# Three attentions and a gated layer: work reordered across engines, layer norms and filler rewritten

**Profile.** How to read it: one execution, slowest core, us unless ns; L and a number is a source line. 1 busy time by engine, 2 the same in 40 slices (tenths; PEclk the granted TensorE clock), 3 DMA queues, 4 the chain that set the end, 5 groups by cost and what they waited for, 6 DMA issues and landing times.

```text
span 76.1 us, 1730 instructions; the slowest of 8 cores (74.9 to 76.1 us)
## 1 busy us (share of the span) xinstructions
PE 68.9 (91%) x648; PEld 59.5 (78%) x648; DVE 32.5 (43%) x92; ACT 34.4 (45%) x141; POOL 15.4 (20%) x23
## 2 busy tenths in 40 slices
PE   4999869997989999996999998999989998999970
PEld 4998469967979998574999996998346997988960
DVE  2005797704620377989300073249557000460350
ACT  0602499520032339899037013127998638401700
POOL 7990000000200002559300020000554300020000
DMA  0899899999899999998500000000000000000001
GB/s 11 216 184 282 237 305 294 324 278 307 249 309 368 300 274 242 278 257 255 152 11 9 0 0 0 0 9 0 0 0 0 0 0 9 0 0 0 0 0 43
DMA packets 6713, 9.89 MB, mean 130 GB/s; under 512 B 721, under 2 KB 5041, under 8 KB 6706
## 3 DMA queue, kind: packets, MB, share of 16 engines
q1 hardware_dynamic: 6512, 9.60, 43.9%
q10 hardware_dynamic: 194, 0.20, 1.2%
HBM read 9.71 MB, written 0.08 MB: 129 GB/s over the span
## 4 chain that ended last, share of the span: by engine, by line
PE 76%; ACT 12%; DVE 6%; issue 2%; POOL 1%; DVEq 0%
PE bank L251 26%; PE bank L380 13%; ACT probs L562 11%; PE bank L261 9%; PE bank L298 7%; PE bank L330 6%; PE bank L286 4%; PE bank L309 3%; PE bank L412 2%; DVE nmax L669 2%; PE bank L392 2%; PE bank L541 2%; DVE ntail L755 2%; PE bank L268 1%; POOL probs L844 1%
## 5 line engine op out<-in xcount | busy, mean ns | idle before, releaser
L562 ACT ACTIVATE probs<-bank,nmax 128x77 f32<-128x77 f32 (+1 forms) x52 | 16.9, 368 | 4.5 <-DVE nmax L669 4.5
L844 POOL TENSOR_TENSOR probs<-probs,recip 128x512 f32<-128x512 f32 (+1 forms) x10 | 8.6, 869 | 22.4 <-DVE recip L688 22.4
L562 ACT ACTIVATION_READ_ACCUMULATOR probs<-bank,nmax 128x1 f32 x52 | 12.1, 233 | 0.0
L380 PE MATMUL bank<-nT,w 128*128 128x128 f32 x80 | 10.0, 280 | 0.0
L298 PE MATMUL bank<-second,probs 128*77 128x128 f32 (+1 forms) x60 | 8.6, 276 | 1.2 <-ACT probs L562 0.8
L298 PEld LDWEIGHTS bank<-second,probs 128*77 128x77 f32 (+1 forms) x60 | 6.9, 146 | 3.6 <-issue 3.2
L380 PEld LDWEIGHTS bank<-nT,w 128*128 128x128 f32 x80 | 9.2, 192 | 0.5
L669 DVE TENSOR_REDUCE nmax<-bank 128x4 f32<-128x308 f32 (+3 forms) x17 | 7.7, 495 | 3.2 <-PE bank L286 2.5
L261 PE MATMUL bank<-zeros 128*128 128x128 f32 x48 | 7.4, 315 | 1.1 <-DVE zeros L655 1.1
L261 PEld LDWEIGHTS bank<-zeros 128*128 128x128 f32 x48 | 6.9, 226 | 1.1 <-DVE zeros L655 1.1
L848 POOL TENSOR_TENSOR rstd<-ve,half 128x1 f32<-128x1 f32 x3 | 1.7, 551 | 28.7 <-DVE ve L742 28.7
(11 more groups left out here) (99 smaller groups left out, 96.9 us busy)
## 6 DMA issues: line engine op xcount, KB each, us to landing
w<-in_w SPq DMA_DIRECT2D x5, 640.0 KB, 8.3
wo<-in_wo SPq DMA_DIRECT2D x2, 800.0 KB, 12.6
wk<-in_wk SPq DMA_DIRECT2D x2, 640.0 KB, 8.8
wv<-in_wv SPq DMA_DIRECT2D x1, 1280.0 KB, 17.0
w<-in_w SPq DMA_DIRECT2D x1, 400.0 KB, 7.5
second<-in_second SPq DMA_DIRECT2D x1, 384.0 KB, 5.8
first_k<-in_first_k SPq DMA_DIRECT2D x2, 128.0 KB, 3.3
tails_qk<-in_tails SPq DMA_DIRECT2D x4, 64.0 KB, 5.9
```

The costliest lines, as they stand in the source:

```text
L380: return nc.tensor.matmul(dst[:, n * TOK:n * TOK + TOK], w1[:, w, col:col + 128], nT[:, :], start=False, stop=last)
L562: done = nc.scalar.activation(probs[:, g, c], bank("S", a, tile)[:, j * keys:j * keys + keys], ACT.Exp, bias=nmax[:, a, g, first + j:first ...
L844: nc.gpsimd.tensor_tensor(p, p, recip[:, a, g, :].unsqueeze(2).broadcast_to([128, 4, keys]), ALU.mult).then_inc(norm_done, 1)
```

**Timings so far.**

- time, median of 3: 77.81 us (77.64 to 79.1)
- profiled execution, span of the slowest core: 76.1 us (cores 74.9 to 76.1)
- TensorE matmul busy: 68.9 us, 91%
- VectorE, ScalarE, GpSimd busy: 32.5, 34.4, 15.4 us
- granted TensorE clock: 1.00 on all cores
- HBM read: 9.71 MB, mostly before 37 us

**Task.**

```
x0 = attention(x, ctx; 20 heads of 8) @ to_out + b + x     # its object, others and ip key sets are empty: 77 text keys only
n  = layer_norm(x0);  x1 = x0 + attention(n, n;   20 heads of 64) @ a1_wo + bo
n  = layer_norm(x1);  x2 = x1 + attention(n, ctx; 20 heads of 64) @ a2_wo + bo
n  = layer_norm(x2);  h = n @ w1 + b1;  a, gate = split(h)
out = (a * gelu(gate)) @ w2 + b2 + x2                      # w1: 160 x 1280, w2: 640 x 160
```

**Change tried.**

- Zero products: 6 at the start stay, the two sets of 4 in the first attention go, 10 after the cross-attention become 8. Context keys of the first part (now 6 blocks of 77 columns, before 5 of 96) stand partly where zero products stood.
- First attention: groups 1, 2 and 3 are subtracted by VectorE and take one exponential each (before 1 and 3); their sums are VectorE's.
- Residual and bias: the bias is added on VectorE (GpSimd for the first) from a copy broadcast by its load; the product of ones and bias is gone four times.
- Layer norm: epsilon is folded into a second, constant set of statistics, the centred rows are scaled on VectorE, and plain transposes follow, the tail's first.
- Self-attention: values in 3 tiles (before 4), the last group divided on VectorE, heads of the first pair ahead of the last turn.
- Cross-attention: half of the first tile of context values is computed in the norm's gap, scores start before the last query tile, one copy of values goes to ScalarE and two copies of turned tiles to VectorE. Its exponentials stay all on ScalarE.
- Feed-forward: each of the five linear blocks has a bank of its own.
- Loads: `second` is split, four small loads of `wo0_tail`, bias broadcast to 128 partitions, context keys' second part and all tails before the first projection weight.

```diff
-WARM_UP, WARM_TURNS, WARM_AFTER_A2 = 6, 4, 10
-SUBTRACTED = ((0, 1), (0, 3))
+WARM_UP, WARM_AFTER_A2 = 6, 8
+SUBTRACTED = ((0, 1), (0, 2), (0, 3))
+BY_VECTOR = ((1, 4),)
-K2_PARTS = (range(0, 5), range(5, MB))
+K2_PARTS = (range(0, 6), range(6, MB))
...
# loads (SyncE)
+            sp.dma_start(second[:, :], d["second"][:, 0:3 * DIM]).then_inc(ld_second, 16)
+            sp.dma_start(ident, d["second"][:, IDENT_AT:IDENT_AT + 128]).then_inc(ld_ident, 16)
             load_keys(0)
             sp.dma_start(x_in[:, :], d["x"]).then_inc(ld_x, 16)
+            sp.dma_start(bias[:, :, :].rearrange("p k n -> p (k n)"), d["bias"].unsqueeze(0).broadcast_to([128, 4 * DIM])).then_inc(ld_bias, 16)
+            for r in range(4):
+                sp.dma_start(wo0_tail[row_group(r), :], d["second"][0:TAIL, 3 * DIM:4 * DIM]).then_inc(ld_wo0_tail, 16)
             sp.dma_start(vectors[:, :], d["vectors"]).then_inc(ld_vectors, 16)
...
             load_keys(1)
...
+            for n, (col, width) in enumerate(VN):
+                load_tail(WV1, tails_1, n + 1, 512, col, width)
+            load_w1(WQ1)
+            load_w1(WK1)
             load_w1(WV1)
...
# first attention (TensorE)
             turn(0, 0)
             turn(0, 1)
-            pe.wait_ge(*is_drained("CKT"))
-            warm(WARM_TURNS, place[("CQT",)][0])
             turn(0, 2)
             turn(0, 3)
-            warm(WARM_TURNS, place[("CQT",)][0])
+            free("K2", 0)
+            pe.wait_ge(ld_wk2[0], 16)
+            context_keys(range(0, 2))
             turn(0, 4)
...
# residual (TensorE)
-                products(bank("OUT", k)[:, 0:DIM], [(ident, xb[:, k, :] if k else x_in[:, :]), (ones[:, :], bias[:, k * DIM:k * DIM + DIM])], True, False)
+                nc.tensor.matmul(bank("OUT", k)[:, 0:DIM], ident, xb[:, k, :], start=True, stop=False)
...
# layer norm (TensorE, VectorE)
-                products(bank("LTT", k)[:, 0:TOK], [(z[:, k, MAIN:], scaling[:, :])]).then_inc(*fills("LTT", k))
-                products(bank("LT", k)[:, 0:TOK], [(z[:, k, 0:MAIN], scaling[:, :])]).then_inc(*fills("LT", k))
+                nc.tensor.transpose(bank("LTT", k)[:, 0:TOK], z[:, k, MAIN:], ident).then_inc(*fills("LTT", k))
...
+                nc.tensor.transpose(bank("LT", k)[:, 0:TOK], z[:, k, 0:MAIN], ident).then_inc(*fills("LT", k))
...
-                nc.vector.tensor_scalar(ve[:, k, :], mv[:, k, 1:2], EPS, None, ALU.add).then_inc(stats_done, 1)
...
+                nc.vector.tensor_scalar(centred[:, k, MAIN:], x[:, MAIN:], mv[:, k, 0:1], None, ALU.subtract)
+                nc.vector.tensor_scalar(centred[:, k, 0:MAIN], x[:, 0:MAIN], mv[:, k, 0:1], None, ALU.subtract).then_inc(centred_done, 1)
...
+                nc.vector.tensor_tensor(xb[:, k + 1, :], x, bias[:, k + 1, :], ALU.add).then_inc(*drains("OUT", k))
                 dve.wait_ge(rstd_done, k + 1)
...
-                nc.vector.tensor_scalar(scaling[:, :], ident, rstd[:, k, :], None, ALU.mult).then_inc(z_done, 1)
-                nc.vector.tensor_copy(xb[:, k + 1, :], x).then_inc(*drains("OUT", k))
+                nc.vector.tensor_scalar(z[:, k, 0:MAIN], centred[:, k, 0:MAIN], rstd[:, k, :], None, ALU.mult).then_inc(z_done, 1)
...
# self-attention (VectorE), division of its last group
+            divide(1, 4)
...
# cross-attention (TensorE)
+            context_values(0, (0,))
+            turn_normalised_tail(1)
             turn_normalised(1)
...
-            for pair in range(PAIRS):
-                scores(2, pair)
-            context_values(0)
+            scores(2, 0)
+            q2_mains(3)
...
+            context_values(0, (1,))
             turn(2, 0)
...
# feed-forward (TensorE)
+            for c in range(FB):
+                mains(WFF, bank(f"F{c}"), 0, 128 * c, True).then_inc(*fills(f"F{c}"))
...
-            products(bank("F2")[:, 0:DIM], [(ones[:, :], bias[:, 3 * DIM:4 * DIM])], True, False)
```

More of the change, by code:

```diff
@@ L200, in exps_done, with is_normed @@
             return (exp_done, SUBTRACTED.index((a, g)) + 1) if (a, g) in SUBTRACTED else is_drained("S", a, tiles_of(g)[-1][0] if a else g)
-        TAIL_LOADS = {WQ1: 3, WK1: 3, WQ2: 4, WFF: 4, WV1: 4}
+        def is_normed(a, g):
+            return (divided[a], 1) if (a, g) in BY_VECTOR else (norm_done, sum((a0, g0) not in BY_VECTOR for a0 in (1, 2) for g0 in range(GROUPS) if (a0, g0) <= (a, g)))
+        TAIL_LOADS = {WQ1: 3, WK1: 3, WQ2: 4, WFF: 4, WV1: 3}
         @block.sync
         def _(sp):
-            for c, loaded in enumerate((ld_k0, ld_k1)):
-                sp.dma_start(first_k[:, c, :], d["first_k"][c]).then_inc(loaded, 16)
-            sp.dma_start(second[:, :], d["second"]).then_inc(ld_second, 16)
             def load_w1(j):
@@ L237, in _ @@
             sp.dma_start(wo2[:, :, :], d["wo2"].rearrange("(m p) n -> p m n", p=128)).then_inc(ld_wo2, 16)
-            for r, (first, count) in enumerate(TEN_TILES):
-                load_tail(WFF, tails_ff, r, 0, 128 * ((first + FB) % MB), 128 * count)
+            load_tail(WFF, tails_ff, 0, 0, FFI, 384)
+            load_tail(WFF, tails_ff, 1, 0, FFI + 384, 256)
+            load_tail(WFF, tails_ff, 1, 256, 512, 128)
+            load_tail(WFF, tails_ff, 2, 0, 0, 256)
+            load_tail(WFF, tails_ff, 3, 0, 256, 256)
             load_w1(WFF)
@@ L272, in scores @@
                 blocks, k, keys = pair_blocks(pair), k1 if a == 1 else k2, KEYS[a]
[L273 to L282, removed]
                 for n, m in enumerate(blocks):
@@ L355, in context_keys, with output @@
+            def output(k, pair, blocks=None):
+                blocks, wo = pair_blocks(pair) if blocks is None else blocks, wo1 if k == 1 else wo2
+                for m in blocks:
+                    done = nc.tensor.matmul(bank("OUT", k)[:, 0:DIM], oT[:, m, :], wo[:, m, :], start=False, stop=(m == MB - 1))
+                if pair == PAIRS - 1:
+                    done.then_inc(*fills("OUT", k))
             def context_keys(blocks):
                 for m in blocks:
-                    part = m // len(K2_PARTS[0])
+                    part = int(m not in K2_PARTS[0])
@@ L358, in context_keys @@
                     n, col = m - K2_PARTS[part][0], m * 128
-                    if n == 0:
-                        free("K2", part)
-                    pe.wait_ge(ld_wk2[part], 16)
-                    done = products(bank("K2", part)[:, n * CTXP:n * CTXP + CTXP], [(wk2[:, c, col:col + 128], ctxT[:, c, :]) for c in range(2)])
+                    done = products(bank("K2", part)[:, n * CTX:n * CTX + CTX], [(wk2[:, c, col:col + 128], ctxT[:, c, 0:CTX]) for c in range(2)])
                     if m == K2_PARTS[part][-1]:
@@ L364, in context_keys, with context_values @@
                         done.then_inc(*fills("K2", part))
-            def context_values(n):
+            def context_values(n, chunks=(0, 1)):
                 col, width = VN[n]
-                free("V2", n)
-                pe.wait_ge(ld_wv2, 16)
-                products(bank("V2", n)[0:CTX, 0:width], [(ctxT[:, c, 0:CTX], wv2[:, c, col:col + width]) for c in range(2)]).then_inc(*fills("V2", n))
+                for c in chunks:
+                    done = nc.tensor.matmul(bank("V2", n)[0:CTX, 0:width], ctxT[:, c, 0:CTX], wv2[:, c, col:col + width], start=(c == 0), stop=(c == 1))
+                    if c == 1:
+                        done.then_inc(*fills("V2", n))
@@ L377, in turn_normalised, with tail_product, tails_of_self @@
-                products(bank("LT", k)[:, 0:TOK], [(z[:, k, 0:MAIN], scaling[:, :])]).then_inc(*fills("LT", k))
+                nc.tensor.transpose(bank("LT", k)[:, 0:TOK], z[:, k, 0:MAIN], ident).then_inc(*fills("LT", k))
+            def tail_product(dst, n, rows, weights, start):
+                nc.tensor.matmul(dst[:, n * TOK:n * TOK + TOK], weights[rows, :], ntail[rows, :], start=start, stop=False)
+            def tails_of_self():
+                pe.wait_ge(*is_drained("LTT", 0))
+                for w in (WQ1, WK1, WV1):
+                    pe.wait_ge(ld_tail[w], 16 * TAIL_LOADS[w])
+                for n in range(4):
+                    free("P", n)
+                for m in range(4):
+                    for n in range(4):
+                        tail_product(bank("P", n), m, row_group(n), tails_1[:, 128 * m:128 * m + 128], m == 0)
+                free("P", 4)
+                for n in range(3):
+                    free("V1", n)
+                for m in range(4):
+                    tail_product(bank("P", 4), m, row_group(0), tails_1[:, 512 + 128 * m:640 + 128 * m], m == 0)
+                    if m < 3:
+                        _, width = VN[m]
+                        rows = row_group(m + 1)
+                        nc.tensor.matmul(bank("V1", m)[:, 0:width], ntail[rows, :], tails_1[rows, 512:512 + width], start=True, stop=False)
@@ L395, in qk_mains @@
-            def qk_mains(n):
-                kind, first, count, _, _ = QK_TILES[n]
-                w = WQ1 if kind == "Q" else WK1
```

(127 more changed lines are left out.)

409 lines of the change are left out of this document (217 added, 192 removed).

**Forecast.** TensorE was taken to bound the kernel almost everywhere. Terms of 0.9, 1.5, 1.3, 1.6 and 0.5 us summed to 5.8, kept as 5.5: 77.8 - 5.5 = 72.3 us, range 70.3 to 75.2.

**After the run.** The edit saved 3.5% of the run time.

The changed kernel takes 75.43 us (median of 4, 74.67 to 77.35), the kernel before 77.88 us beside it. The ratio is 0.9654, with a 95% interval of 0.9583 to 0.9724: 2.5 us by the medians, 2.7 us by the ratio. The forecast was 72.3 us (70.3 to 75.2). The profiled execution took 74.67 us. Medians are over all executions of a kernel and ratios over the fast ones alone (at most 1.5% above its fastest, no die behind the other), so a ratio need not be that of the two medians.

A forecast was written before the change was run, and what follows sets the result against it.

The forecast's parts named there:

- all that does not add: Whole kernel: the terms' sum of 5.8 us was cut to 5.5 us for what doesn't add.
- First attention, 0.9 us: First attention: eight zero products, a bias product and three exponentials go; VectorE then bounds the stretch, so only 0.9 us counted.
- Norms, 0.5 us each: Layer norms: epsilon add and scaled identity leave the path, one-pass transposes replace products; 0.5 us each, 1.5 us.
- Self-attention, 1.3 us: Self-attention's end: last group divided on VectorE beside GpSimd, first heads moved ahead of its turn; 1.3 us.
- Cross-attention, 1.6 us: Cross-attention: half the context values fill the second norm's gap, a bias product goes, scores start before the last query tile; 1.6 us.
- Feed-forward, 0.5 us: Feed-forward: with a bank for each block, VectorE's first gated product starts earlier than 71.66; 0.5 us.
- the way to the other side: Loads: first projection weight, behind some thirteen more transfers, could stall TensorE 5 us, giving about 78 us; given little chance.

**Why the prediction missed.**

The direction was right: TensorE's fixed sequence bounds the kernel, and shortening it made it faster. The main cause of the measured gain is that: **with the products that the change removed put back as zero products, and everything else left as changed, the kernel took 78.23 us, 0.9966 of the kernel before (interval 0.9906 to 1.0026), so the 3.5% gain is gone; 2.95 of the 3.57 us by which the stages had got shorter came back.** Of these, 2.05 us are in the first attention, more than it had gained, because context keys now stand there too. The parts do not add up to the whole, since putting other context keys back alone cost 1.51 us too, and the self-attention's first half gave 0.61 us back.

The size was wrong, 72.3 us forecast and 75.4 measured. The gains of the stages were summed to 5.8 us, and on an undisturbed core they measured 3.57. Missing are 0.73 us in the layer norms, 0.77 in the cross-attention, 0.54 in the self-attention and 0.19 in the rest. Another 1.1 us of the 3.57 did not reach the time, because the slowest core gained less than the others; the forecast had kept 0.3 us for all that does not add. Step by step:

- **First attention, 0.9 us, because VectorE would bound it after the zero products had gone: the size right, the bound not.** It measured 0.86 us. On a core at full clock TensorE waited 1.00 us for ScalarE's copy of the queries' tail, then ran from the first turn to the last product with the values without a gap. The first turn came 0.91 us later behind the first maximum than before, and from it to the statistics 6.64 us passed, before 8.42. That the sum met the forecast is in part luck. Each set of four zero products was worth 0.89 us of TensorE's time when it was put back.
- **Norms, 0.5 us each: too large.** They gave 0.16, 0.33 and 0.28 us. The chain to the normalised tail did shorten by about 0.5 us (20.99 - 18.53 = 2.46 us before, 19.71 - 17.75 = 1.96 after, in the first norm). But the gap between the end of the tail's copy and the first product that uses it grew from 0.15 to 0.47 us there. The compiled wait list of that product has six waits behind the one that blocks, before it had one. With these waits moved ahead of the filler the three norms took 2.44, 2.43 and 2.43 us, 0.72 us less in all, which is nearly all that the forecast lacked here (0.73). The Trainium skill, page "Perfetto Trace Analysis", section "Identifying Dependency Chains", says that an instruction with several engines to wait for may get semaphore instructions of its own in front; this trace agrees: four such instructions stand there, before one, at about 0.1 us each.
- **Self-attention, 1.3 us, for the new order of heads and the division on VectorE: wrong reason.** With the old order and division put back, the stage from the last reciprocal to the statistics took 7.28 us against 7.25. That stage did gain 1.37 us, but 0.80 of it by the context keys: their bank is free early, so four blocks run between the turns while ScalarE computes exponentials, and none is left for the end or the norm. With them back in the old places it took 8.05 us and the norm behind it 0.71 us more. What gave the other 0.57 us was not tested apart; the bias product that is gone, 0.27 us, stands there. The forecast also left out the first half, which lost 0.61 us. Of this 0.4 us is the tile of the last queries and keys, whose four tail blocks now use one row group: forty instructions took 2.02 us even with the values' tails moved away, against 1.61 before, and the last eight started 0.11 us apart where before two started in each such step. No run gave that tile a second group. The Trainium skill, page "TensorE: Matmul & The Clock Gate", section "Part 3: Packing small matmuls — row/col tiling", has the weight load of a small product overlap with products in flight only where the row groups differ; the trace agrees.
- **Cross-attention, 1.6 us: measured 0.83.** A bias product was taken at its row's 0.43 us; start to start its two instructions take 0.27 us (60.08 to 60.35 us before). And ScalarE, not TensorE, releases the first heads: they wait for the bank of the last group's scores. With one copy moved from ScalarE to VectorE and another cut to one column they started 0.61 us earlier, and the stage ended 0.40 us earlier.
- **Feed-forward, 0.5 us: measured 0.35.**
- **That every core gains alike: a step taken without a reason.** The stages shortened by 3.57 us, the time by 2.5 to 2.7. The medians of the cores' spans fell from about 75.6 to 72.0 us, the slowest core's only from 76.1 to 73.3 (in the three executions compared). Three things spread the cores.
  - First, the clock: the emptier first norm leaves TensorE idle for about half of 2 us, and on 29 of 208 cores of kernels with this gap the mean clock was 0.976 to 0.979. In the seven of them that were traced the granted clock went to 0.50, which is 1.2 GHz, for 3.4 us behind the norm, and that cost 1.6 us. With five zero products in the gap none of 48 cores showed it, and none of 32 each with the gap 0.15 or 0.42 us shorter.
  - Second, the loads: GpSimd's first residual waits for x and the bias, and the first projection weight is issued at 13.19 us instead of 5.85, behind thirteen more transfers, so that TensorE waited for the one for up to 1.4 us and for the other for up to 1.7 us on single cores. The forecast had named the late weight as the way to the other side, but as an all-or-nothing loss of 5 us with a small chance. The late weight and the late bias came as a loss of some tenths to 2 us on some core in seven of eight traced executions of the changed kernel and its variants, and the slowest of eight sets the time.
  - Third, the start: the slowest core of the profiled execution had its first maximum at 8.19 us against a median of 7.11, which is its whole distance from the median span (72.8 against 71.8 us). The kernel before has such a late core too, so this spread is not shown to be new.

What each of the three is worth in the median is not settled: filling the gap gave 75.09 us (ratio 0.9600, interval 0.9548 to 0.9653), which the measurement doesn't separate from the changed kernel. An earlier load of the weight or the bias wasn't tried.

**What to carry to other kernels.**

Where an in-order TensorE sequence is the chain, a filler product is worth what it takes from start to start. Here useful work moved into its gaps was worth 1.51 us, and a new order of heads and division nothing. Before such work is credited, look at what else stands at the gap's end: the bank it writes, the row groups it shares, the waits listed behind the blocking one. On eight cores read the spread of every stage, not the slowest core's trace alone: a shorter kernel meets its loads sooner and may drop its clock, and either on one core is the time.

**What the runs showed of the hardware.**

- Waits listed behind the one that blocks stood in semaphore instructions of their own, up to two waits in each, and each such instruction cost TensorE about 0.1 us though its waits were long fulfilled: gaps of 0.05, 0.15, 0.25 and 0.47 us with none, one, two and four of them.
- The granted clock fell to 0.50 within a microsecond of a stretch in which TensorE had been busy 0.93 of 2 us, and stayed there while TensorE was fully busy again, until about 23.4 us, 3.4 us after it fell.
- Early in the kernel the same two products took 0.80 us on one core and 0.49 us on another of the same execution. With the old order of heads and division put back, they took 0.80 us on a core whose record of the full clock begins at 10.4 us, and 0.49 us on cores where it begins at 4.5 to 6.5 us.
- Three tail products of values took 0.07 us of a stage when they ran beside products of another row group, and 1.13 us alone.
- A transfer of a 32-row tail took the issuing queue 0.42 us or more (up to 1.07), as long as one of 640 KB (0.43), so nine of them held the next weight back by 5.2 us on one core and 4.2 us on another.
